# Attention 1 of a fused block: the score products over 128 rows only, and the value products of a head pair summed in one region

**Trace summary.** The page is one execution under the profiler, slowest core; times in us unless marked ns, Lnnn a source line. Parts: engine busy times, 40 slices in busy tenths (PEclk is TensorE's granted clock), DMA queues, the critical chain, the costliest instruction groups (busy, mean ns, idle before and its releaser), DMA issues.

```text
span 220.2 us, 4023 instructions; the slowest of 8 cores (213.4 to 220.2 us)
## 1 busy us (share of the span) xinstructions
PE 201.4 (91%) x1428; PEld 183.1 (83%) x1428; DVE 151.7 (69%) x327; ACT 132.1 (60%) x317; POOL 66.3 (30%) x70
## 2 busy tenths in 40 slices
PE   7989899998879999999999999199989999998984
PEld 7979799896769999999999999194667799987973
DVE  1737999746765447887766780786697869876774
ACT  2345733544146679976776662818468999876081
POOL 8590000900023300033113316060836466650000
PEclk9999999999999999999999999769999999999998
DMA  5678998040290003989999999965000000000001
GB/s 117 163 249 150 238 375 301 18 48 0 89 271 24 0 3 128 250 266 180 292 307 295 271 232 298 230 110 109 0 3 1 1 0 3 0 0 3 0 1 51
DMA packets 9174, 27.96 MB, mean 127 GB/s; under 512 B 2242, under 2 KB 5890, under 8 KB 6530
## 3 DMA queue, kind: packets, MB, share of 16 engines
q1 hardware_dynamic: 5698, 23.70, 35.3%
q0 software_dynamic: 2560, 3.15, 11.0%
q10 hardware_dynamic: 896, 0.85, 1.4%
HBM read 25.33 MB, written 0.26 MB: 116 GB/s over the span
## 4 chain that ended last, share of the span: by engine, by line
PE 63%; DVE 23%; issue 7%; ACT 4%; POOL 2%; DVEq 0%; ACTq 0%; POOLq 0%
PE bank L453 29%; PE bank L755 11%; PE bank L474 4%; DVE x L1249 3%; PE bank L707 3%; PE bank L575 3%; PE bank L783 2%; DVE prob_lo L385 2%; PE bank L353 2%; DVE xn L1256 2%; POOL ex L397 1%; DVE q L385 1%; DVE x L1236 1%; PE bank L652 1%; PE bank L598 1%
## 5 line engine op out<-in xcount | busy, mean ns | idle before, releaser
L453 PE MATMUL bank<-slots_sb,ring 128*128 128x128 f32 x256 | 29.9, 275 | 0.0
L453 PEld LDWEIGHTS bank<-slots_sb,ring 128*128 128x128 f32 x256 | 29.3, 192 | 0.0
L397 POOL TENSOR_TENSOR ex<-ex,row_inv 128x512 f32<-128x512 f32 x20 | 20.8, 1040 | 23.5 <-DVE row_inv L382 23.4
L755 PE MATMUL bank<-w_s,h_s 128*128 128x256 f32 x192 | 26.9, 300 | 0.4 <-issue 0.4
L755 PEld LDWEIGHTS bank<-w_s,h_s 128*128 128x128 f32 x192 | 25.4, 206 | 0.8 <-issue 0.8
L388 POOL TENSOR_TENSOR eo_s<-eo_raw,eo_s 128x256 fp32r<-128x256 f32 x7 | 8.3, 1179 | 52.6 <-ACT eo_s L1091 52.6
L364 ACT ACTIVATE ex<-bank,neg_max 128x256 f32<-128x256 f32 x40 | 18.6, 470 | 7.0 <-DVE neg_max L376 6.9
L1080 ACT ACTIVATE ex<-bank,b_sb 128x128 f32<-128x128 f32 x64 | 18.0, 382 | 6.3 <-PE bank L453 6.3
L385 DVE TENSOR_TENSOR w_s<-ring,w_s 128x1024 fp32r<-128x1024 f32 x16 | 19.4, 1219 | 0.7
L376 DVE TENSOR_REDUCE neg_max<-bank 128x2 f32<-128x512 f32 x20 | 13.8, 691 | 8.2 <-PE bank L843 5.2
L1038 ACT ACTIVATE w_s<-ring 128x1024 fp32r<-128x1024 f32 x16 | 16.8, 1067 | 3.7 <-PE bank L755 3.7
(11 more groups left out here) (214 smaller groups left out, 489.3 us busy)
## 6 DMA issues: line engine op xcount, KB each, us to landing
ring<-in_w SPq DMA_DIRECT2D x16, 1024.0 KB, 11.9
k_both<-k POOLq DMA_DIRECT2D x8, 256.0 KB, 5.9
kv_raw<-in_w_kv SPq DMA_DIRECT2D x2, 768.0 KB, 13.1
slot_raw<-in_slots SPq DMA_DIRECT2D x1, 1024.0 KB, 4.9
b_sb<-in_b POOLq DMA_DIRECT2D x8, 128.0 KB, 8.0
ring<-in_w_q SPq DMA_DIRECT2D x1, 1024.0 KB, 17.1
ring<-in_w_out SPq DMA_DIRECT2D x1, 1024.0 KB, 15.1
ring<-in_wf SPq DMA_DIRECT2D x1, 768.0 KB, 17.0
```

Source lines behind the costliest of these rows:

```text
L397: nc.gpsimd.tensor_tensor(ex[:, u % 4, :, :], ex[:, u % 4, :, :], row_inv[:, u % 4, :].unsqueeze(2).to_broadcast([P, 2, N]), ALU.mult).the ...
L453: last = nc.tensor.matmul(dst, l, r, start=i == 0, stop=i == len(prods) - 1)
L755: last = nc.tensor.matmul(bank(O0 + e % 2)[:, 0:D], l, r, start=hc == 0 and i == 0, stop=hc == HT - 1 and i == 2)
```

**Old kernel.**

| what | value |
|---|---|
| time, median of 3 runs | 221.78 us (221.26 to 221.83) |
| the profiled execution | 222.02 us, its span 220.2 us |
| spans of the 8 cores | 213.4 to 220.2 us |
| busy share of the span | PE 91%, DVE 69%, ACT 60%, POOL 30% |
| last experts' products end, first head's scores start | 147.9 us, 160.2 us |
| last output projection of attention 1 starts | 203.6 us |
| six chained 128-row products of 256 columns (chain of waits, 195.6 us) | 0.70 us |
| one oT_hi copy on ScalarE, one oT_lo subtraction on VectorE (64 x 256) | 374 ns, 416 ns, 16 of each |
| second half of k_both issued by GpSimd | from 144.75 us |

**Computes.**

```python
x = x + L0_xattn(layernorm(x), ctx)              # attention 0, 16 heads of 16
x = x + L0_ffn(layernorm(x))                     # soft mixture of 8 experts
x = x + L1_xattn(layernorm(x), ctx)              # attention 1: here
x = x + L1_ffn(layernorm(x))                     # token mixing and gate

def L1_xattn(x, cond, w_q, w_k, w_v, w_out, b_out):
    q = (x @ w_q).reshape(B, SQ, 16, 64)         # SQ = 256
    k = (cond @ w_k).reshape(B, SKV, 16, 64)     # SKV = 256
    v = (cond @ w_v).reshape(B, SKV, 16, 64)
    attn = softmax(einsum('bqhd,bkhd->bhqk', q, k) * 64 ** -0.5)
    out = einsum('bhqk,bkhd->bqhd', attn, v).reshape(B, SQ, 1024)
    return out @ w_out + b_out
```

**Modification.** k's low part gets a copy in both halves, k_low, made by eight transfers of 256 KB on the sync queue, so q1 against k_low is again a 128-row product (it adds the term q_lo*k_lo, which was left out before). The values lie in v1_hi and v1_lo with 64 zero columns between the two heads of a pair; the first head takes the columns [v, 0], the second [0, v], and the products of both heads add up in one region of 128 rows, which one ScalarE copy and one VectorE subtraction read. GpSimd writes the zero columns. k_low lies over slots and comb, v1_lo over h_s.

```diff
-        v1 = sb("v1", [P, 2, NT, A1], F32R)
+        v1_hi = sb("v1_hi", [P, NT, HP, 3, HD1], F32R)
...
+        with nc.sbuf_tensor("k_low", [P, H, N], F32R) as k_low:
+            pass
...
+        with nc.sbuf_tensor("v1_lo", [P, NT, HP, 3, HD1], F32R) as v1_lo:
+            pass
...
                     if n % (H // 2) == 0:
                         pe.wait_ge(k_both_loaded[2 * n // H], 64)
+                        pe.wait_ge(k_low_loaded[2 * n // H], 64)
                     pe.wait_ge(exp_ready, u - 1)
-                    dst = halves(bank(S0 + u % 2))
                     for q in range(NT):
-                        nc.tensor.matmul(dst[:, q, :], q1[:, n, q * P:q * P + P], k_both[:, n, :], start=q == 0, stop=False,
-                                         skip_group_check=True)
-                    for q in range(NT):
-                        last = nc.tensor.matmul(dst[:, q, :], q1[r, n, q * P:q * P + P], k1[r, 1, p, :], start=False,
-                                                stop=q == NT - 1, skip_group_check=True)
+                        qq = slice(q * P, q * P + P)
+                        last = products(halves(bank(S0 + u % 2))[:, q, :], [
+                            (q1[:, n, qq], k_both[:, n, :]), (q1[:, n, qq], k_low[:, n, :])])
...
-                    cols = slice(p * P, p * P + P)
-                    products(halves(bank(O0 + p % 2))[:, hd % 2, :], [x for k in range(NT) for x in terms(
-                        v1[:, 0, k, cols], v1[:, 1, k, cols], prob_hi[:, hd % 2, k, :],
-                        prob_lo[:, hd % 2, k, :])]).then_inc(pv_done, 1)
+                    first = HD1 * (hd % 2)
+                    v_hi, v_lo = (v.rearrange("p t h a d -> p t h (a d)")[:, :, p, first:first + P] for v in (v1_hi, v1_lo))
+                    for k in range(NT):
+                        for i, (l, r) in enumerate(terms(v_hi[:, k, :], v_lo[:, k, :], prob_hi[:, hd % 2, k, :], prob_lo[:, hd % 2, k, :])):
+                            last = nc.tensor.matmul(bank(O0 + p % 2)[:, 0:N], l, r, start=hd % 2 == 0 and k == 0 and i == 0,
+                                                    stop=hd % 2 == 1 and k == NT - 1 and i == 2)
+                    last.then_inc(pv_done, 1)
...
-            for i in range(2):
-                r = slice(HD1 * i, HD1 * i + HD1)
-                last = nc.scalar.activation(oT_hi[r, p % 2, :], halves(bank(O0 + p % 2))[r, i, :], ACT.Copy)
-            last.then_inc(oT_hi_ready, 1)
+            nc.scalar.activation(oT_hi[:, p % 2, :], bank(O0 + p % 2)[:, 0:N], ACT.Copy).then_inc(oT_hi_ready, 1)
...
-                    for i in range(2):
-                        rr = slice(HD1 * i, HD1 * i + HD1)
-                        last = dve_lo(oT_lo[rr, p % 2, :], halves(bank(O0 + p % 2))[rr, i, :], oT_hi[rr, p % 2, :])
-                    last.then_inc(oT_lo_ready, 1)
+                    dve_lo(oT_lo[:, p % 2, :], bank(O0 + p % 2)[:, 0:N], oT_hi[:, p % 2, :]).then_inc(oT_lo_ready, 1)
...
+            nc.gpsimd.memset(v1_hi[:, :, :, 1, :].bitcast(F32), 0.0).then_inc(v1_hi_zero, 1)
             pool_b2(pool, 0)
             pool_b2(pool, 1)
...
             pool.wait_ge(w2_lo, 2 * E)
             pool_k_both(pool, 1)
+            pool.wait_ge(eo_part, E)
+            nc.gpsimd.memset(v1_lo[:, :, :, 1, :].bitcast(F32), 0.0).then_inc(v1_lo_zero, 1)
             pool.wait_ge(xn_made, 2)
...
+        def sp_k_low(sp, part):
+
+            pairs = slice(part * HP // 2, (part + 1) * HP // 2)
+            for i in range(2):
+                for half in range(2):
+                    sp.dma_start(k_low[half * HD1:half * HD1 + HD1, part * H // 2 + i:(part + 1) * H // 2:2, :].bitcast(F32),
+                                 k1[i * HD1:i * HD1 + HD1, 1, pairs, :].bitcast(F32)).then_inc(k_low_loaded[part], 16)
...
+            sp.wait_ge(g_lo, lo_of("kp3"))
+            sp_k_low(sp, 0)
+            sp.wait_ge(ct_lo, E)
+            sp_k_low(sp, 1)
```

More of the change, by code:

```diff
@@ L181, in xattn_ffn_kernel @@
         k1 = sb("k1", [P, 2, HP, N], F32R)
-        v1 = sb("v1", [P, 2, NT, A1], F32R)
+        v1_hi = sb("v1_hi", [P, NT, HP, 3, HD1], F32R)
+        sb("beside_v1", [P, 2 * NT * A1 - 3 * NT * HP * HD1], F32)
         kv_raw = sb("kv_raw", [KC, 2, 2, A1], F32)
@@ L281, in xattn_ffn_kernel @@
         k_both_loaded = [sem("k_both0_loaded"), sem("k_both1_loaded")]
+        k_low_loaded = [sem("k_low0_loaded"), sem("k_low1_loaded")]
+        v1_hi_zero, v1_lo_zero = sem("v1_hi_zero"), sem("v1_lo_zero")
         o0_ready, kv_loaded = sem("o0_ready"), sem("kv_loaded")
@@ L831, in pe_attention1 @@
                 if n < H:
-                    p, r = n // 2, slice(HD1 * (n % 2), HD1 * (n % 2) + HD1)
                     if n % 4 < 2:
@@ L978, in act_hi @@
                 t, half = int(name[2]) % 2, int(name[2]) // 2
-                nc.scalar.activation(v1[:, 0, t, half * 512:half * 512 + 512], src, ACT.Copy).then_inc(g_hi, 1)
+                act.wait_ge(v1_hi_zero, 1)
+                nc.scalar.activation(v1_hi[:, t, half * HP // 2:(half + 1) * HP // 2, 0:3:2, :], src.rearrange(
+                    "p (h a d) -> p h a d", a=2, d=HD1), ACT.Copy).then_inc(g_hi, 1)
                 return
@@ L1203, in dve_task_lo @@
                 t, half = int(name[2]) % 2, int(name[2]) // 2
-                m = slice(half * 512, half * 512 + 512)
-                last = dve_lo(v1[:, 1, t, m], src, v1[:, 0, t, m])
+                dve.wait_ge(v1_lo_zero, 1)
+                v_hi, v_lo = (v[:, t, half * HP // 2:(half + 1) * HP // 2, 0:3:2, :] for v in (v1_hi, v1_lo))
+                last = dve_lo(v_lo, src.rearrange("p (h a d) -> p h a d", a=2, d=HD1), v_hi)
             last.then_inc(g_lo, 1)
```

**Outcome.** Change in run time: -1.0%.

The kernel after takes 219.37 us (218.72 to 219.78, 4 runs) against 221.78 us (221.26 to 221.83): a ratio of 0.9896, 95% interval 0.986 to 0.9932, so 1.5 to 3.1 us less. The profiled execution took 218.72 us, with a span of 216.8 us on core 2.

What follows compares the result with a forecast made beforehand. TensorE was taken to set the pace of attention 1's head loop once the pipeline is full. 3.0 + 0.5 + 0.7 - 0.6 = 3.6 us less gave 218.2 us, range 216.6 to 220.4.

Steps and rivals of the forecast that it cites:

- Score products save 0.3 us a head: TensorE, head loop of attention 1: four 128-row score products take 0.46 us instead of 0.77 us, 0.3 us less per head.
- Ten heads while TensorE is full, so 3.0 us, less 0.6 us for GpSimd in the chain of waits: Attention 1's head loop: some ten heads run with TensorE full, saving 3.0 us, of which some 0.6 us won't be realised.
- The 0.6 us set aside for GpSimd's splits of w_f: Around 186 to 189 us GpSimd, 3.91 of 5 us busy, is in the chain of waits: some 0.6 us not realised.
- The first six heads, which wait on scores, maximum and exponentials, give 0.5 us: Start of attention 1's head loop: six heads wait on the chain of scores, maximum and exponentials, giving perhaps 0.5 us.
- The drain behind the last head gives 0.7 us, for one copy and one subtraction less: Behind attention 1's last head: one ScalarE copy and one VectorE subtraction of a pair go, saving about 0.7 us.
- The copies of k's low part land in time: Before attention 1: copies start near 144.8 us, take 5.9 us, and land well before the first head at 160.2 us.
- The rival, a busy sync queue that holds the first head back by 8.4 us: 2 MB on the sync queue delays the first head to 168.6 us; time 226.6 us; chance of slower 0.07.

**Why the prediction was right in its direction and in the price of the score products, and its gain too high by half.**

The prediction named 218.2 us, 3.6 us less; the kernel after took 219.37 us, 2.4 us less.

**The cause.** The time fell from 221.78 to 219.37 us because attention 1's stage, from the first head's scores to the end of the last output projection, is 2.78 us shorter. With the score products over 128 rows alone the stage fell by 1.68 us, with the values' new layout and its single copies and subtractions alone by 0.81 us. On TensorE the four score products of a head and the way to the transposes went from 0.77 to 0.48 us. What costs there is the switch between products of 128 and 64 rows: with the same four products of before in alternating order, so with four switches in place of two, they took 1.14 us and the stage grew by 4.3 us. Four products that all use 128 rows have no switch, and follow each other in 0.12 us; that two of them multiply 64 more rows showed no cost.

The Trainium skill, "TensorE: Matmul & The Clock Gate", section "The mechanism", says that TensorE pulls a weight load ahead of running matmuls when it targets row groups that don't conflict, or the background buffer. The traces agree as far as they go: between products over 128 rows a load starts 0.12 us ahead of its matmul (179.68 and 179.80 us in the trace of the alternating order), and behind a switch load and matmul start together, at 180.01 us. Which of the two conditions fails no run here shows.

**Score products save 0.3 us a head: right.** It was 0.29 us in the head shown, 4.6 us for sixteen; in the whole stage TensorE's busy time fell from 41.31 to 37.00 us, so by 4.3 us.

**Ten heads while TensorE is full, so 3.0 us, less 0.6 us for GpSimd in the chain of waits: the step that failed.** That TensorE was busy throughout in two windows of 4 and 5 us was taken as the limit of ten heads. The 2.4 us so forecast were 1.4: from head 7's maximum to head 15's (13.85 to 33.34 us behind the first head's scores before, 13.31 to 31.41 after) the gain was 1.39 us, and behind it, up to the last prob_lo, nothing, as heads past the last have no score products. The other side of the account is TensorE's waits: 1.91 us before, 4.20 us after, so 2.3 us of the 4.3 us freed became waits, for VectorE's prob_lo (the low part of the probabilities) and, in the first heads, for ScalarE's exponentials. In the 4 us from 12.0 us behind the first head's scores TensorE was busy for only 3.46 us before the change already, with VectorE at 3.86; after it, for 2.85 us with VectorE at 3.91. That VectorE is the limit there was shown: 1.4 us more work on it made the stage 1.21 us longer. Taking apart the block of its two q subtractions (they make the low parts of q) gave back only 0.40 us, and as much (0.44 us) in the kernel before. Of the other waits after, 1.39 + 0.35 us for ScalarE and 0.50 + 0.48 + 0.33 us for prob_lo elsewhere, no run took one away; their cause is read from the trace only. The 0.6 us set aside for GpSimd's splits of w_f wasn't tried by a run either, but in this stage the chain of waits of the kernel after (core 2) holds none of them, where that of the kernel before (core 0) held one of 1.26 us from 187.25 us. Ahead of the 0.48 us wait at 25 us it runs over VectorE, through the next block of two q subtractions:

```profile
180.75 0.68 DVE prob_lo L392
...
181.53 0.68 DVE q L392
...
182.24 0.26 DVE q L392
...
182.97 0.69 DVE neg_max L383
...
183.69 0.70 DVE prob_lo L392
...
184.53 0.63 PE bank L360 x4
```

So setting something aside was right in kind but too little, and the splits that it named are not what the chain shows in the way afterwards.

**The first six heads, which wait on scores, maximum and exponentials, give 0.5 us: right.** Head 6's maximum came 0.55 us earlier (10.47 us behind the first head's scores instead of 11.02).

**The drain behind the last head gives 0.7 us, for one copy and one subtraction less: right.** From the last prob_lo to the end of the last output projection it took 4.51 us before and 3.7 us after. In the chain of waits, core 0 before and core 2 after:

```profile
201.81 0.38 ACT oT_hi L1115
...
202.20 0.39 ACT oT_hi L1115
...
203.04 0.44 DVE oT_lo L385
...
203.62 0.96 PE bank L598 x6
```

```profile
199.34 0.39 ACT oT_hi L1122
...
199.76 0.44 DVE oT_lo L392
...
200.33 0.95 PE bank L605 x6
```

From the first copy (oT_hi) over the subtraction (oT_lo) to the projection it is 1.81 us before and 0.99 us after. In the loop itself the saved copies and subtractions, 3 us on each of the two engines, gave nothing by themselves (with the values alone the last prob_lo came at 39.84 us, as before); beside the shorter score products they gave the 0.29 us by which both parts together exceed their sum.

**The copies of k's low part land in time: right, with less room than thought.** The first head's scores started 0.04 us behind the last q product, so they waited for no copy. But 5.9 us for each, as k_both's copies took before, was too short: they took 8.2 us, k_both's own went from 5.9 to 8.0 us, and the sync queue needed 13.5 us to issue the eight. The rival, a busy sync queue that holds the first head back by 8.4 us, found no support.

**The sum.** 1.9 us in the loop (predicted 2.9), 0.8 us in the drain (0.7) and 0.1 to 0.2 us behind it make 2.8 to 2.9 us a core; the measured 2.4 us of the slowest core, with 1.5 to 3.1 us as its interval, fits that, and the difference isn't resolved. The 219.37 us lie inside the predicted 216.6 to 220.4 us and above the 218.2 us named.

**What to carry to other kernels.**

Between products over 128 rows, a product over 64 rows was dearer here than one that fills all 128 rows (0.77 against 0.48 us for the four of a head); where it has to stay, put those of one kind side by side (0.77 against 1.14 us). Before crediting time freed on a full engine head by head, look at the second-busiest engine in each few microseconds of the loop: its idle time there bounds what can be gained, and the rest comes back as waits. Copies saved in a loop that another engine paces counted here almost only once, at the drain.

**What the hardware showed that was not expected.**

- A 64-row product behind a 128-row one took 381 ns instead of 275 ns, and the step back to 128 rows 0.21 to 0.31 us instead of 0.12 us. Two switches cost a head 0.29 us, the next two 0.37 us.
- A copy or subtraction of 128 x 256 from PSUM took about as long as one of 64 x 256: 389 ns against 374 ns on ScalarE and 408 ns against 416 ns on VectorE.
- The granted clock fell inside the stage in single cores. In the kernel before, core 5 (first head at 157.83 us), behind 2 us in which TensorE was busy for 1.09 us:

```profile
161.83:163.83 2.00, 1.09 (x7) 0.80 (x7) 1.53 (x7) 1.82 (x8) 1.53 (x2) 1.00 0.00 0
163.83:165.83 2.00, 2.00 (x13) 1.72 (x12) 1.35 (x3) 1.38 (x5) 1.59 (x2) 0.74 0.00 0
165.83:167.83 2.00, 2.00 (x9) 1.55 (x9) 1.41 (x4) 1.53 (x6) 0.99 (x1) 0.50 0.01 4
```

 A granted clock of 0.50 is 1.2 GHz. That stage took 46.15 us instead of 44.34 us. Core 7 had nearly the same stretch (TensorE busy for 1.14 of 2 us, 4.0 us behind its first head's scores) and kept 1.00, so that stretch alone doesn't decide it.
